# Copying source columns for 12 instead of 8 of every 125 edge tiles, from byte offsets made on the chip

## What was changed

Twelve units of each 25 have a special tile instead of eight. Of the 128 columns of such a tile VectorE copies 56 (before 53) and ScalarE 72 (before 75). The list holds byte offsets: the node numbers are loaded in the first stage, multiplied by four on VectorE, stored to DRAM and read from there in chunks; a column is addressed as four bytes of `nT` instead of one 32-bit element. The number of columns per unit goes from about 17 to about 27 on VectorE and from 24 to about 35 on ScalarE. ScalarE loads its chunk into registers in two parts and copies the second part after the message activation.

```diff
-SPECIAL = [2, 5, 8, 11, 14, 17, 20, 23]
-COLS = dict(vector=53, scalar=75)
+SPECIAL = [1, 3, 5, 7, 9, 11, 13, 15, 17, 19, 21, 23]
+COLS = dict(vector=56, scalar=72)
 COLBUF = 4
 LEADIN = 4
 HALF_AT = 13
 LIST_AT = (21, 8)
-LOAD = 32
+LOAD = dict(vector=32, scalar=48)
+LISTED = 656
...
+    byte_list = {who: nc.dram_tensor("bytes_for_" + who, (LISTED * LOAD[who],), I32, kind="Internal").ap() for who in COLS}
+    assert all(LISTED >= UNITS + LEADIN + ROUND and LISTED * LOAD[who] % P == 0 for who in COLS)
...
+    nT_bytes = nT.bitcast(U8)
...
+    all_cols = hot_ring[:, :, :, :].rearrange("p s t w -> p (s t w)").bitcast(I32)[:, 0:sum(LISTED * LOAD[who] // P for who in COLS)]
...
+        store_column_bytes(eng)
...
+                for who, words in column_parts():
+                    eng.dma_start(words, a["cols_" + who]).then_inc(s_cols, 16)
...
+        def column_bytes():
+            eng.wait_ge(s_cols, 16 * len(COLS))
+            eng.tensor_scalar(all_cols, all_cols, 4, None, ALU.mult).then_inc(s_byte, 1)
...
+    def part_of(who, chunk, part, parts):
 
         first, last = by(who, chunk), by(who, chunk + 1)
-        _, nodes = nc.values_load_multi_w_load_instructions(
-            lists[who][:, chunk, 0:last - first], engines=[eng.engine], min_val=0, max_val=N - 1,
+        return first + (last - first) * part // parts, first + (last - first) * (part + 1) // parts
+
+    def loaded_columns(eng, who, chunk, part=0, parts=1):
+
+        first, last = part_of(who, chunk, part, parts)
+        at = first - by(who, chunk)
+        _, starts = nc.values_load_multi_w_load_instructions(
+            lists[who][:, chunk, at:at + last - first], engines=[eng.engine], min_val=0, max_val=4 * (N - 1),
             skip_runtime_bounds_check_because="an edge's source is a node")
-        of = [nT[:, ds(node, 1)] for node in nodes]
+        return starts
+
+    def copied_columns(eng, who, copy, chunk, starts, part=0, parts=1):
+
+        first, last = part_of(who, chunk, part, parts)
+        of = [nT_bytes[:, ds(start, 4)] for start in starts]
         for j in range(last - first):
-            if j % 3 == 0:
-                for ap in of[j:j + 3]:
+            if j % 6 == 0:
+                for ap in of[j:j + 6]:
                     eng.lower_ap(ap)
             special, at = divmod(first + j, COLS[who])
             at += COLS["vector"] if who == "scalar" else 0
-            end = copy(colbuf[:, special % COLBUF, at:at + 1], of[j])
+            end = copy(colbuf[:, special % COLBUF, at:at + 1].bitcast(U8), of[j])
         return end
+
+    def column_parts():
+
+        at = 0
+        for who in COLS:
+            words = LISTED * LOAD[who] // P
+            yield who, all_cols[:, at:at + words]
+            at += words
+
+    def store_column_bytes(eng):
+        eng.wait_ge(s_byte, 1)
+        for who, words in column_parts():
+            eng.dma_start(byte_list[who].rearrange("(p c) -> p c", p=P), words).then_inc(s_stl, 16)
...
-                          a["cols_" + who][ds(chunk * LOAD, n * LOAD)].unsqueeze(0)).then_inc(done, 16)
+                          byte_list[who][ds(chunk * LOAD[who], n * LOAD[who])].unsqueeze(0)).then_inc(done, 16)
...
+        eng.wait_ge(s_stl, 16 * len(COLS))
...
             if i in (0, HALF_AT):
                 wait_alone(eng, list_in[i // HALF_AT], 32 * r + 32)
-            copied_columns(eng, "scalar", eng.copy, i + LEADIN).then_inc(col_ok["scalar"], 1)
+            starts_a = loaded_columns(eng, "scalar", i + LEADIN, 0, 2)
+            copied_columns(eng, "scalar", eng.copy, i + LEADIN, starts_a, 0, 2)
+            starts_a = loaded_columns(eng, "scalar", i + LEADIN, 1, 2)
             eng.wait_ge(pre_mm, r * ROUND + i + 1)
             scalar_message(eng, i, p_pre[:, i % 2, 0:TILES * H].rearrange("p (k n) -> p k n", n=H)).then_inc(msg_ok, 1)
+            copied_columns(eng, "scalar", eng.copy, i + LEADIN, starts_a, 1, 2).then_inc(col_ok["scalar"], 1)
...
-            copied_columns(eng, "vector", eng.tensor_copy, i + LEADIN).then_inc(col_ok["vector"], 1)
+            starts_v = loaded_columns(eng, "vector", i + LEADIN)
+            copied_columns(eng, "vector", eng.tensor_copy, i + LEADIN, starts_v).then_inc(col_ok["vector"], 1)
```

More of the change, by code:

```diff
@@ L4 @@
 from contextlib import ExitStack
-F32, I32 = mybir.dt.float32, mybir.dt.int32
+F32, I32, U8 = mybir.dt.float32, mybir.dt.int32, mybir.dt.uint8
 ALU, ACT, AX = mybir.AluOpType, mybir.ActivationFunctionType, mybir.AxisListType
@@ L117, in program @@
     win_from = upper[:, in_ring:in_ring + UNITS]
-    lists = {who: sb("columns_for_" + who, [1, LEADIN + ROUND, LOAD], I32) for who in COLS}
+    lists = {who: sb("columns_for_" + who, [1, LEADIN + ROUND, LOAD[who]], I32) for who in COLS}
     colbuf = sb("colbuf", [H, COLBUF, P], F32)
@@ L216, in program @@
     lead_in = sem("first_columns_in")
+    s_cols = sem("column_nodes_in")
+    s_byte = sem("column_bytes")
+    s_stl = sem("column_bytes_stored")
     s_nt = sem("nodes_kept")
@@ L239, in program @@
     assert sum(COLS.values()) == P and len(SPECIAL) % COLBUF == 0
-    assert all(by(who, k + 1) - by(who, k) <= LOAD for who in COLS for k in range(ROUND))
+    assert all(by(who, k + 1) - by(who, k) <= LOAD[who] for who in COLS for k in range(ROUND))
     EARLY = BLAG
@@ L497, in vector_nodes @@
         steps += [piece_end(1, ALU.min, n) for n in range(len(pieces))]
-        beside = {5: [late_fold], STARTS_AT - 1: [window_starts], STARTS_AT: [window_spread], STARTS_AT + 1: steps[0:2]}
+        beside = {5: [late_fold], STARTS_AT - 1: [window_starts], STARTS_AT: [window_spread], STARTS_AT + 1: steps[0:2] + [column_bytes]}
         for k in range(PAIRS):
@@ L567, in cols_value @@
         return r * ROUND + chunks
-    def copied_columns(eng, who, copy, chunk):
+    def part_of(who, chunk, part, parts):
         first, last = by(who, chunk), by(who, chunk + 1)
-        _, nodes = nc.values_load_multi_w_load_instructions(
-            lists[who][:, chunk, 0:last - first], engines=[eng.engine], min_val=0, max_val=N - 1,
+        return first + (last - first) * part // parts, first + (last - first) * (part + 1) // parts
[4 more added lines that the diff above has]
+            lists[who][:, chunk, at:at + last - first], engines=[eng.engine], min_val=0, max_val=4 * (N - 1),
             skip_runtime_bounds_check_because="an edge's source is a node")
-        of = [nT[:, ds(node, 1)] for node in nodes]
+        return starts
+    def copied_columns(eng, who, copy, chunk, starts, part=0, parts=1):
+        first, last = part_of(who, chunk, part, parts)
+        of = [nT_bytes[:, ds(start, 4)] for start in starts]
         for j in range(last - first):
-            if j % 3 == 0:
-                for ap in of[j:j + 3]:
+            if j % 6 == 0:
+                for ap in of[j:j + 6]:
                     eng.lower_ap(ap)
@@ L667, in vector_first @@
         for chunk in range(LEADIN):
-            copied_columns(eng, "vector", eng.tensor_copy, chunk).then_inc(col_ok["vector"], 1)
+            starts_v = loaded_columns(eng, "vector", chunk)
+            copied_columns(eng, "vector", eng.tensor_copy, chunk, starts_v).then_inc(col_ok["vector"], 1)
     def vector_last(eng):
@@ L678, in scalar_first @@
         for chunk in range(LEADIN):
-            copied_columns(eng, "scalar", eng.copy, chunk).then_inc(col_ok["scalar"], 1)
+            starts_a = loaded_columns(eng, "scalar", chunk, 0, 2)
+            copied_columns(eng, "scalar", eng.copy, chunk, starts_a, 0, 2)
+            starts_a = loaded_columns(eng, "scalar", chunk, 1, 2)
+            copied_columns(eng, "scalar", eng.copy, chunk, starts_a, 1, 2).then_inc(col_ok["scalar"], 1)
     def sync_round(eng, r, g, steps):
@@ L1059, in _laid_out @@
         at = [COLS[who] * len(SPECIAL) * k // ROUND for k in range(chunks + 1)]
-        listed = np.zeros((chunks + LEADIN + ROUND, LOAD), part.dtype)
+        listed = np.zeros((LISTED, LOAD[who]), part.dtype)
         for k in range(chunks):
             listed[k, 0:at[k + 1] - at[k]] = part[at[k]:at[k + 1]]
-        d["cols_" + who] = listed.reshape(-1)
+        d["cols_" + who] = listed.reshape(P, -1)
     return {k: np.ascontiguousarray(t) for k, t in d.items()}
```

## The computation

```python
def _mlp2(h, W1, b1, W2, b2):
    return jax.nn.silu(h @ W1 + b1) @ W2 + b2
h_nodes = _mlp2(x, node_W1, node_b1, node_W2, node_b2)
h_edges = _mlp2(edge_attr, edge_W1, edge_b1, edge_W2, edge_b2)
msg_in = jnp.concatenate([h_nodes[dst], h_nodes[src], h_edges], axis=-1)
msgs = _mlp2(msg_in, msg_W1, msg_b1, msg_W2, msg_b2)
agg_sum = jax.ops.segment_sum(msgs, dst, num_segments=num_nodes)
counts = jax.ops.segment_sum(jnp.ones((msgs.shape[0],), msgs.dtype), dst, num_segments=num_nodes)
agg = agg_sum / jnp.maximum(counts, 1.0)[:, None]
upd = _mlp2(jnp.concatenate([x, agg], axis=-1), upd_W1, upd_b1, upd_W2, upd_b2)
out = x + upd
# out is layer-normalised, x is added, and the sum is normalised again
```

## Baseline

| | before |
|---|---|
| time, median of 3 | 3760.99 us (3760.01 to 3763.41) |
| profiled execution, its own time | 3762.92 us |
| its span in the trace | 3761.0 us |
| TensorE (PE) busy | 2772.8 us |
| VectorE (DVE) busy | 2202.2 us |
| ScalarE (ACT) busy | 2360.3 us |
| GpSimd (POOL) busy | 2790.2 us |
| granted TensorE clock, mean | 0.754 of full speed |
| chain that ended last | POOL 66%, issue 21%, DMA 6%, PE 6% |

### One profiled run, no edit

The page is one execution under the profiler, slowest core; times in us unless marked ns, Lnnn a source line. Parts: engine busy times, 40 slices in busy tenths (PEclk is TensorE's granted clock), DMA queues, the critical chain, the costliest instruction groups (busy, mean ns, idle before and its releaser), DMA issues.

```text
span 3761.0 us, 81262 instructions
## 1 busy us (share of the span) xinstructions
PE 2772.8 (74%) x16024; PEld 2173.9 (58%) x16024; DVE 2202.2 (59%) x14002; ACT 2360.3 (63%) x17035; POOL 2790.2 (74%) x2948
## 2 busy tenths in 40 slices
PE   5787777776777777776778687777767767777775
PEld 2665556565565555565566565555655556565563
DVE  4556655646656556556556465565565665565665
ACT  4766665666666665656666566666666666666563
POOL 4777777777777777777777777777777777777774
PEclk7867777878777777868767777777778787777676
DMA  7444444444444444444443444444444444434441
GB/s 216 92 91 98 89 95 84 86 98 92 92 98 92 90 89 86 95 97 90 95 89 82 97 92 92 98 90 89 89 88 95 98 87 96 90 81 98 92 92 43
DMA packets 259854, 352.17 MB, mean 94 GB/s; under 512 B 107224, under 2 KB 194119, under 8 KB 249486
## 3 DMA queue, kind: packets, MB, share of 16 engines
q1 hardware_dynamic: 163052, 245.71, 30.1%
q0 software_dynamic: 94624, 99.25, 12.8%
q10 hardware_dynamic: 1666, 1.95, 0.2%
HBM read 333.83 MB, written 12.82 MB: 92 GB/s over the span
## 4 chain that ended last, share of the span: by engine, by line
POOL 66%; issue 21%; DMA 6%; PE 6%; DVE 1%; SPq 0%; ACT 0%; DVEq 0%; POOLq 0%
POOL b_ring L717 66%; DMA b_ring<-b_table,src 5%; PE p_pre L622 2%; PE p_pre L616 1%; PE p_sum L631 1%; PE p_hid L726 1%; DMA work<-in_xT 1%; PE p_hid L355 0%; PE p_pre L625 0%; PE p_pre L367 0%; DMA b_table<-to_ab 0%; DMA b_m<-in_msg_b 0%; DVE p_last L869 0%; PE p_sum L367 0%; DVE to_ab L509 0%
## 5 line engine op out<-in xcount | busy, mean ns | idle before, releaser
L717 POOL DMA_INDIRECT b_ring<-b_table,src x2925 | 2767.8, 946 | 894.9 <-issue 878.8
L582 ACT COPY colbuf<-shared 64x1 f32 x15096 | 1463.2, 187 | 179.2 <-issue 171.7
L622 PE MATMUL p_pre<-b_ring,ident 128*128 128x320 f32 (+1 forms) x1250 | 626.6, 592 | 783.5 <-DMA b_ring<-b_table,src 776.9
L616 PEld LDWEIGHTS p_pre<-wa_ring,comb 128*128 128x128 f32 x6250 | 1014.2, 242 | 266.3 <-issue 230.2
L616 PE MATMUL p_pre<-wa_ring,comb 128*128 128x64 f32 x6250 | 1020.4, 324 | 73.5 <-issue 60.1
L636 ACT ACTIVATE msg<-p_pre 128x320 f32<-128x320 f32 x625 | 273.3, 437 | 1093.4 <-PE p_pre L622 828.6
L798 DVE TENSOR_TENSOR agg<-agg,p_sum 65x64 f32 x625 | 136.3, 218 | 1326.5 <-PE p_sum L631 1222.6
L582 DVE COPY colbuf<-shared 64x1 f32 x10667 | 804.4, 138 | 127.2 <-issue 76.6
L631 PEld LDWEIGHTS p_sum<-hot_ring,msg 128*65 128x65 f32 x6250 | 593.1, 173 | 255.6 <-issue 145.4
L622 PEld LDWEIGHTS p_pre<-b_ring,ident 128*128 128x128 f32 x1250 | 254.8, 253 | 827.5 <-DMA b_ring<-b_table,src 824.1
L642 ACT ACTIVATE comb<-p_hid,b_e 64x320 f32<-64x320 f32 x1250 | 646.1, 517 | 63.2 <-PE p_hid L726 54.7
(11 more groups left out here) (105 smaller groups left out, 593.0 us busy)
## 6 DMA issues: line engine op xcount, KB each, us to landing
e_ring<-in_edgeT SPq DMA_DIRECT2D x250, 320.0 KB
shared<-in_dst_row SPq DMA_DIRECT2D x125, 640.0 KB
b_ring<-b_table,src POOLq DMA_INDIRECT x2925, 2.4
e_ring<-in_edgeT SPq DMA_DIRECT2D x50, 400.0 KB
shared<-in_dst_row SPq DMA_DIRECT2D x25, 800.0 KB
wa_ring<-a_table SPq DMA_DIRECT2D x625, 16.0 KB
work<-in_xT SPq DMA_DIRECT2D x25, 250.0 KB
work<-in_x SPq DMA_DIRECT2D x25, 250.0 KB
```

What stands on the lines that cost most here:

```text
L582: end = copy(colbuf[:, special % COLBUF, at:at + 1], of[j])
L616: return eng.matmul(p_pre[:, i % 2, k * H:(k + 1) * H], comb[:, i % 2, k * P:(k + 1) * P], wa_ring[:, i % RING, :], start=k == 0, stop=False)
L622: last = eng.matmul(p_pre[:, i % 2, 0:n * H], ident[:, :], b_ring[:, slot, 0:n, :].rearrange("p k n -> p (k n)"), start=False, stop=n == T ...
L717: eng.indirect_dma_start(b_ring[:, b_slot(i), k, :], None, b_table, bass.IndirectOffsetOnAxis(ap=src[:, u * TILES + k:u * TILES + k + 1], ...
```

## Measured

New time over old: 1.3145, so slower.

The changed kernel takes 4945.87 us (median of 8 runs, 4944.63 to 4948.64); the kernel before took 3763.37 us beside it. The ratio is 1.3145, with a 95% interval of 1.3131 to 1.3159: it is 31% slower.

What follows compares the result with a forecast made beforehand. GpSimd's gathers were taken to bound the kernel: 3,761 us minus 125 us for 100 fewer gathers plus 1 us for preparing the list gave 3,637 us. It predicted 3,640 us, 3,630 to 3,690 us with 8 chances in 10.

Steps and rivals of the forecast that it cites:

- the second, half-size load: ScalarE's register load of the second part of its list in each unit, put at about 0.4 us.
- The form of the sum: ScalarE's time for a unit with 34.6 columns and a second load: 1.4 + 3.35 + 0.4 = 5.2 us.
- what shows when nothing covers the load: Register loads of a chunk, said to show as 0.61 us uncovered; in a unit they hide behind line 642.
- The way to a slower kernel: Both ScalarE loads uncovered at 0.61 us: unit 5.95 us, 625 of them 3,720 us, end 3,820 us; slower had chance 0.09.
- GpSimd's bound and the 125 us: GpSimd's gathers set the time at 1.247 us each; 100 fewer save 125 us, leaving 5.64 us a unit.
- the whole first stage: Before the units: multiply, store and reload of the list, mostly hidden by GpSimd's first eight units, add about 1 us.
- The few us that the prediction saw lost beside each update: Eight units in the ring absorb short stalls, but catching up is slower; a few us may be lost at each update.
- A column copied as four bytes costs about what one float does: Column copies: four bytes expected to cost about one float; ScalarE's column was put at 97 ns.
- VectorE close to its limit, but below it: VectorE's unit: about 4.2 us for 27 columns, roughly 0.8 us of one-hots and add, plus node update; under 5.64 us.

## Afterwards

### Why the prediction was wrong

**The main cause.** The change splits ScalarE's list of about 35 words a unit into two register loads, and the second one starts 68 bytes into its chunk. It takes 3.65 to 3.9 us in most units where the first, of 17 words too, takes 1.25 us; in a unit of 7.60 us ScalarE stands empty for 2.77 us, waiting for it ahead of the message activation. With those words moved 12 bytes on, so that the load starts on a multiple of 16 bytes, and nothing else changed, the kernel took 3650.8 us instead of 4945.9 us. From its first message to its last a unit took 7.69 us in the mean in the changed kernel and 5.63 us with the words moved, 4798.7 against 3515.2 us in all; that is 1,283.5 of the 1,295 us between the two. With the words moved 4 bytes on, to a multiple of 8 bytes only, the kernel took 4947.8 us (one run). The kernel before, with its own single list moved 4 bytes off such a start, went from 3763.8 to 4559.6 us (one run).

**The step that failed.** The prediction said that the second, half-size load costs ScalarE about 0.4 us, and its unit therefore 5.2 us, under GpSimd's 5.64 us. The form of the sum was right: message, hidden layer, 34 to 35 copies and the uncovered part of the second load add to 7.6 us in the trace. That one term was scaled down from a load that happened to start on a multiple of 16 bytes, and from its uncovered part (0.61 us for 24 words), not from its whole duration. The prediction called 0.61 us what shows when nothing covers the load; that reading was wrong, as the load takes 1.49 us there (80.65 to 82.14 us) and ten copies queued ahead of it cover the rest. The term measured 2.77 us uncovered, seven times as much. It was the address that made it large: with the load on a multiple of 16 bytes the hole is 0.18 us in a unit where no wait for TensorE hides it. The way to a slower kernel had the right place and the wrong size for the same reason: it allowed 0.61 us for each load and ended at 3,820 us.

**What could have been seen.** The duration of register loads is in the trace of before, under the line that issues them: 1.49 us for 24 words on ScalarE. In the same trace VectorE's loads of 5 window starts took 0.59 us from byte 0 and 1.19 us from byte 20. The prediction used neither.

**GpSimd's bound and the 125 us.** The prediction let GpSimd's gathers set the time, so that 100 fewer of them save 125 us. That was right as a mechanism, and hidden by the load. In the kernel with the second part realigned, 2,825 gathers run from 65.75 to 3608.2 us. Against the kernel before (2,925 gathers from 63.41 to 3721.96 us, 1.251 us each) the 100 missing ones save 125.1 us. Given back are 2.3 us by a later first gather (the prediction allowed 1 us for the whole first stage), 9 us because a gather now takes 1.254 us with its gap, and 2.7 us after the last one. That makes 111.1 us, the difference of the two spans, and puts the kernel at 3,651 us where the sum gave 3,637. Where the extra 2.3 us in the first stage come from was not tried. The few us that the prediction saw lost beside each update did not show: of GpSimd's 867.0 us idle there, 851.5 us are its own "issue".

**A column copied as four bytes costs about what one float does.** Held: 100 ns against 97 ns a column on ScalarE, and 1323.6 / 16907 = 78 ns against 75 ns on VectorE, in the realigned kernel.

**VectorE close to its limit, but below it.** Held, as far as the realigned kernel shows: its load of 27 words takes 2.30 us, it has 6% of the chain, and GpSimd's own stream has 48%. In the changed kernel it mostly waits for TensorE's sums (1482.6 us ahead of the add).

**TensorE's clock.** Its busy time grew from 2772.8 to 3870.5 us with nearly the same matmuls, which looks like a cause. The stretch of 2000 to 2146 us tells otherwise. The busy times in it in the changed kernel (columns: PE, PEld, DVE, ACT and POOL busy with counts, granted clock, DMA share, GB/s):

```profile
2000.00:2146.00 146.00, 117.46 (x488) 83.81 (x488) 86.04 (x624) 91.03 (x714) 82.53 (x87) 0.55 0.29 64
```

The same stretch in the kernel with the realigned list:

```profile
2000.00:2146.00 146.00, 118.29 (x666) 88.95 (x665) 114.10 (x845) 124.86 (x981) 110.44 (x117) 0.77 0.46 92
```

In the first, TensorE is held up until ScalarE's message is there (911.4 us ahead of the sums over the whole span, against 131.1 us in the realigned kernel), is granted 0.55 of full speed, and so is mostly at the lower of its two levels, 1.2 of 2.4 GHz; the same busy time yields 488 matmul records instead of 666. The clock came back with the load's address alone (0.543 to 0.755 over the whole span), so it is a consequence of the waits. No run separates how much of the 1,295 us it carries, but it can't be much: TensorE has 5% of the chain that ended last in the changed kernel and 6% in the kernel before, and of the 1754.8 us that ScalarE sat idle ahead of the messages 1726.1 us ended on its own stream.

**A figure of the Trainium skill beside it.** The Trainium skill, on its page "Runtime: NRT & Kernel Launch", section "Instruction fetch mechanics", gives about 200 ns per register, even in bulk, for the register loads that the runtime puts around a kernel. The loads here are the kernel's own, from on-chip memory. Those that start off a multiple of 16 bytes come close to it, 3.67 / 17 = 0.216 us a word; those on one do not, 1.49 / 24 = 0.062 us, and for such loads the measurement decides.

### What to carry to other kernels

When a list is read into registers in parts, start every part on a multiple of 16 bytes: pad the list, as was run here, or cut it at 16 words instead of 17, which was not run. A load of registers is no busy time in any table, so before a change adds or splits one, ask the trace for the duration of its line, and for loads of the same kind from other addresses. Where an engine's idle time ends on "issue", look at what its instruction stream does there; and where the median of a line lies between two groups, look at single instances.

### What the runs showed of the hardware

Register loads from on-chip memory, by number of words and start address, with the time that most of them take:

| engine, words | start, bytes modulo 16, from the start of the list | us |
|---|---|---|
| ScalarE, 17 | 0 | 1.25 |
| ScalarE, 18 | 0 | 1.46 |
| ScalarE, 24 | 0 | 1.49 |
| VectorE, 5 | 0 | 0.59 |
| VectorE, 27 | 0 | 2.30 |
| VectorE, 5 | 4, 8 or 12 | about 1.20 |
| ScalarE, 17 and 18 | 4, and 8 | about 3.67 and 3.86 |
| ScalarE, 24 | 4 | 5.15 |

The rows fit one reading. From a multiple of 16, ScalarE takes four words in one step of about 0.25 us (24 words in 6 steps, 1.49 us) and the words left over in single steps (17 words in 5 steps, 1.25 us; one more word adds 0.21 us). From elsewhere every word is a step of 0.21 to 0.24 us. That the steps are reads of 16 bytes is inferred from these sizes and not shown. The few loads that take longer, up to 6.8 us, were not looked into. Nor was SyncE: its loads of the same 5 window starts also come in the two kinds, but in each some take 0.44 us more, and what does that is open.
